# One-hots three groups ahead, a table copy for the second layer's first five groups, and the last chunk but one placed in the last eight groups

**Trace summary.** How to read it: one execution, slowest core, us unless ns; L and a number is a source line. 1 busy time by engine, 2 the same in 40 slices (tenths; PEclk the granted TensorE clock), 3 DMA queues, 4 the chain that set the end, 5 groups by cost and what they waited for, 6 DMA issues and landing times.

```text
span 2188.5 us, 32423 instructions
## 1 busy us (share of the span) xinstructions
PE 1435.1 (66%) x8234; PEld 1251.6 (57%) x8234; DVE 1707.4 (78%) x5100; ACT 946.0 (43%) x2187; POOL 1559.7 (71%) x1665
## 2 busy tenths in 40 slices
PE   5966566666667666766776667566666657666666
PEld 4655565655555555655556556555666556555565
DVE  8659888888878878787867777777777778777775
ACT  8324353444535353444454334344343535344344
POOL 4177777777777777777727777777777777777773
PEclk9879888787978788788888778878786878777788
DMA  2365445454444444444424444444444444444441
GB/s 87 109 179 172 145 144 154 132 151 134 140 131 130 140 134 133 134 142 134 132 68 134 133 134 134 139 126 137 134 133 131 138 134 129 134 134 139 125 138 57
DMA packets 123504, 289.29 MB, mean 132 GB/s; under 512 B 31524, under 2 KB 57056, under 8 KB 123328
## 3 DMA queue, kind: packets, MB, share of 16 engines
q0 software_dynamic: 77824, 212.31, 33.6%
q1 hardware_dynamic: 45504, 74.92, 10.5%
HBM read 275.44 MB, written 8.38 MB: 130 GB/s over the span
## 4 chain that ended last, share of the span: by engine, by line
POOL 46%; issue 21%; DVE 11%; PE 11%; ACT 5%; DMA 4%; SPq 1%; DVEq 1%; ACTq 0%
POOL kvr L789 46%; DVE agg L1709 4%; DMA kvr<-kv_table,srcidx 3%; PE bank L1068 3%; PE bank L1081 3%; DVE prod L1678 1%; ACT apart L1286 1%; PE bank L1025 1%; ACT onehotT L1290 1%; PE bank L804 1%; DVE onehot L1670 1%; DVE msg L1700 1%; PE bank L893 1%; SPq L658 1%; ACT L1245 1%
## 5 line engine op out<-in xcount | busy, mean ns | idle before, releaser
L789 POOL DMA_INDIRECT kvr<-kv_table,srcidx x1612 | 1529.6, 949 | 548.3 <-issue 482.5
L1068 PE MATMUL bank<-q,onehotT 128*128 x3320 | 611.2, 342 | 708.2 <-DVE prod L1678 449.0
L1068 PEld LDWEIGHTS bank<-q,onehotT 128*128 128x128 f32 x3320 | 520.9, 239 | 818.9 <-issue 817.8
L1081 PE MATMUL bank<-msg,onehot 128*128 128x136 f32 x3320 | 615.3, 345 | 2.0 <-DVE msg L1700 2.0
L1081 PEld LDWEIGHTS bank<-msg,onehot 128*128 128x128 f32 x3320 | 575.5, 253 | 3.9 <-DVE msg L1700 3.5
L1296 ACT ACTIVATE bank<-attc 128x32 f32<-128x32 f32 x404 | 81.2, 201 | 1140.0 <-DVE attc L1694 1139.4
L1709 DVE TENSOR_TENSOR agg<-agg,bank 128x136 f32 x1624 | 472.2, 291 | 53.8 <-PE bank L1081 48.3
L1678 DVE TENSOR_TENSOR prod<-kvr,bank 128x512 f32<-128x512 f32 x404 | 276.5, 684 | 277.0 <-DMA kvr<-kv_table,srcidx 236.8
L1286 ACT ACTIVATE apart<-relT,minus_p 128x512 bf16<-128x512 bf16 x416 | 293.8, 706 | 4.3 <-DMA relT<-rel_table 3.8
L1670 DVE TENSOR_TENSOR onehot<-bank,rel 128x512 f32<-128x512 f32 x416 | 283.1, 683 | 0.1
L1700 DVE TENSOR_TENSOR msg<-kvr,bank 128x512 f32<-128x512 f32 x404 | 274.6, 680 | 9.1 <-ACT bank L1296 9.0
(11 more groups left out here) (214 smaller groups left out, 854.5 us busy)
## 6 DMA issues: line engine op xcount, KB each, us to landing
relT<-rel_table SPq DMA_DIRECT2D x104, 512.0 KB, 4.5
kvr<-kv_table,srcidx POOLq DMA_INDIRECT x1612
loop_kv<-kv_table SPq DMA_DIRECT2D x25, 128.0 KB, 3.8
kv_table<-qkv SPq DMA_DIRECT2D x25, 128.0 KB, 3.4
kv_table<-onehot SPq DMA_DIRECT2D x8, 256.0 KB, 2.2
w<-weights SPq DMA_DIRECT2D x2, 840.0 KB, 7.9
loops<-x_in SPq DMA_DIRECT2D x5, 320.0 KB, 6.1
q<-qkv SPq DMA_DIRECT2D x25, 64.0 KB
```

What stands on the lines that cost most here:

```text
L789: pool.indirect_dma_start(kvr[:, n % RING, j, :], None, kv_table[l], bass.IndirectOffsetOnAxis(ap=srcidx[:, step:step + 1], axis=0)).then_ ...
L1068: mm = pe.matmul(bank[2][:, j * D:(j + 1) * D], onehotT[:, m % OHT, j, :], q[:, bass.ds(ranks[j + h], 1), :].rearrange("p a c -> p (a c)") ...
L1081: mm = pe.matmul(sum_ps(n, k), onehot[:, m % OH, j, :], msg[:, n % 2, j, :], start=(m, j) == of[0], stop=(m, j) == of[-1])
```

**Timings so far.**

| what | value |
|---|---|
| time, median of 3 runs (lowest, highest) | 2188.43 us (2187.24, 2188.88) |
| the profiled execution's own time; its span | 2190.46 us; 2188.5 us |
| GpSimd busy | 1559.7 us (71%); 1612 gathers of 949 ns |
| VectorE busy | 1707.4 us (78%) |
| TensorE busy, mean granted clock | 1435.1 us (66%), 0.805 of full |
| ScalarE busy | 946.0 us (43%) |
| chain that ended last, largest parts | GpSimd 46%, issue 21%, VectorE 11%, TensorE 11% |
| VectorE product, message, score sum, one-hot (128x512) | 684, 680, 678, 683 ns each |
| VectorE addition of one sum (128x136) | 291 ns each |

**Task.**

```python
for l in range(2):
    xn = layernorm(x, ln1_g[l], ln1_b[l])
    pos = xn @ Wpos[l] + bpos[l] + deg[:, None] * Wdeg[l][0] + bdeg[l]
    xp = xn + pos
    q, k, v = (xp @ W + b for W, b in ((Wq[l], bq[l]), (Wk[l], bk[l]), (Wv[l], bv[l])))
    att = clip(einsum('ehd,ehd->eh', q[dst], k[src]) / 4, -50, 50)     # per edge, 8 heads
    ex = exp(att - segment_max(att, dst)[dst])
    alpha = ex / segment_sum(ex, dst)[dst]
    x = x + segment_sum(v[src] * alpha, dst) @ Wo[l] + bo[l]
    x = x + gelu(layernorm(x, ln2_g[l], ln2_b[l]) @ W1[l] + b1[l]) @ W2[l] + b2[l]
```

**Modification.** The one-hots of ScalarE are made three groups ahead instead of two; VectorE adds the sums of the group before last after the scores, not around the message. In both layers the dense part of the last chunk but one moves into the last eight groups, at three places in a slot (PRE, MID, POST). A second table, early_table, gets every chunk but the last, whose rows are zero. The first five groups of the second layer gather from it; what is missing is added by a "patch": ScalarE makes one-hots of the sources that lie in the last two blocks (during the first layer, groups 114 to 138), TensorE multiplies them with the last chunk's keys and values, and VectorE adds the product to the gathered rows. Groups from the sixth on wait for the full table as before.

```diff
@@ -135,22 +135,41 @@
 
 
 LATE = NCH - 2
-LATE_DVE = {DVE_LN2: -5, DVE_Y: 1, DVE_LN1: 5, DVE_QKV: 12, DVE_SCORES: 13, DVE_LOOP: 15}
-LATE_PE = {PE_LN2: -4, PE_FF: -3, PE_FF + 1: -2, PE_Y: -1, PE_LN1: 5, PE_QKV: 9}
-LATE_ACT = {ACT_STD2: -6, ACT_LN2: -4, ACT_FF: -3, ACT_FF + 1: -2, ACT_STD1: 2, ACT_LN1: 5, ACT_Q: 13, ACT_LOOP: 14}
-LATE_SP = {SP_OUT: 6, SP_TABLE: 13}
-
-DVE_NEXT, ACT_NEXT = 6, (12, 16)
-
-
-def parts_at(s, late):
+PRE, MID, POST = range(3)
+LATE_DVE = {DVE_NORM: (-8, POST), DVE_O: (-7, MID), DVE_LN2: (-7, POST), DVE_Y: (-4, MID), DVE_LN1: (-4, POST), DVE_QKV: (-3, MID),
+            DVE_SCORES: (13, POST), DVE_LOOP: (15, POST)}
+LATE_PE = {PE_OUT: (-8, POST), PE_O: (-7, PRE), PE_LN2: (-7, POST), PE_FF: (-6, PRE), PE_FF + 1: (-6, POST), PE_Y: (-5, POST),
+           PE_LN1: (-4, POST), PE_QKV: (-3, PRE)}
+LATE_ACT = {ACT_OUT: (-8, POST), ACT_STD2: (-7, PRE), ACT_LN2: (-7, MID), ACT_FF: (-6, MID), ACT_FF + 1: (-6, POST), ACT_STD1: (-4, PRE),
+            ACT_LN1: (-4, MID), ACT_Q: (13, POST), ACT_LOOP: (14, POST)}
+LATE_SP = {SP_OUT: (-3, POST), SP_TABLE: (-3, POST)}
+
+
+EARLY = 5
+LAST_BLOCKS = range(CHUNKS[-1][0], BLOCKS)
+SP_PATCH, ACT_PATCH = -2, (0, 2)
+
+
+def patch_slot(g):
+
+    return 112 + 6 * g
+
+
+
+AHEAD = 3
+
+DVE_NEXT, ACT_NEXT = 6, (12, 14, 16)
+
+
+def parts_at(s, late, where=POST):
 
     for c in range(NCH) if s < GROUPS else reversed(range(NCH)):
         at = s - BASE[c]
-        if c == LATE:
-            moved = [part for part, slot in late.items() if BASE[-1] + slot == s]
-            at = moved[0] if moved else -1 if at in late else at
-        yield c, at
+        moved = [part for part, place in late.items() if c == LATE and place == (s - BASE[-1], where)]
+        for part in moved:
+            yield c, part
+        if where == POST and not moved:
+            yield c, -1 if c == LATE and at in late else at
 
 
 
@@ -261,6 +280,10 @@
                         use(phase, c, "p1", b)
                     elif at == PE_QKV + 1 and CHUNKS[c][1] == 3:
                         use(phase, c, "p2", a)
+        if phase < L:
+            for g in range(EARLY):
+                use(phase, g, "patch0", 1)
+                use(phase, g, "patch1", 3)
     return turns
 
 
...
@@ -407,6 +435,11 @@
         degT = xn[0:BLOCKS, 0, 0, :]
         kv_nat = [(0, 16, onehot[:].rearrange("p o g c -> p (o g c)")), (16, 24, kv_rest), (24, BLOCKS, xn[:, 1, :, :].rearrange("p b c -> p (b c)"))]
         q_nat = qkv[:].rearrange("p u b c -> p u (b c)")[:, :, 0:G * D].rearrange("p u (b c) -> p u b c", c=D)
+
+        srcT = patch[:, 4, :]
+
+        spare = (loop_kv[:].rearrange("p u b c -> p (u b c)"), loops[:].rearrange("p b c -> p (b c)"))
+        hot = [patch[:, k, :] for k in range(4)] + [t[:, k * G * P:(k + 1) * G * P] for t in spare for k in range(3)]
 
         s_x = [sem(f"s_x_in{k}") for k in range(X_LOADS)]
         s_last = sem("s_last")
...
@@ -636,6 +676,7 @@
 
             rel_rows(0)
             rel_rows(1)
+            sp.dma_start(src_table, step_src_f[:, 0:P]).then_inc(s_src_table, 16)
 
             table = kv_table[0].rearrange("(b p) c -> p b c", p=P)
             for i in KV_ORDER:
@@ -676,13 +717,30 @@
                     for j, r in enumerate(read_block_ranks(ENG.SP, b0, nb)):
                         sp.dma_start(x0[:, bass.ds(r, 1), :], by_block[:, b0 + j:b0 + j + 1, :]).then_inc(s_x0, 16)
 
+            def zero_last():
+
+                sp.wait_ge(s_const, CONSTS)
+                table = early_table.rearrange("(b p) (k h) -> p b k h", p=P, h=G * H)
+                for b in read_perm(ENG.SP, LAST_BLOCKS[0], len(LAST_BLOCKS)):
+                    sp.dma_start(table[:, bass.ds(b, 1), :, :].rearrange("p b k h -> p (b k) h"), zeros[:].unsqueeze(1).broadcast_to([P, KV // (G * H), G * H])).then_inc(s_zeroed, 16)
+
+            def load_sources(g):
+
+                sp.wait_ge(s_src_table, 16)
+                if g:
+                    sp.wait_ge(s_hot, g * len(LAST_BLOCKS))
+                sp.dma_start(srcT, src_table[row_of(g):row_of(g) + G, :].rearrange("(a s) e -> a (s e)", a=1).broadcast_to([P, G * P])).then_inc(s_srcT, 16)
+
             def store_table(l, c):
 
                 b0, nb = CHUNKS[c]
                 blocks = read_perm(ENG.SP, b0, nb)
                 table = kv_table[l].rearrange("(b p) c -> p b c", p=P)
+                early = early_table.rearrange("(b p) c -> p b c", p=P)
                 for j, b in enumerate(blocks):
                     sp.wait_ge(*read(l, c, f"p{j}"))
+                    if c < NCH - 1:
+                        sp.dma_start(early[:, bass.ds(b, 1), :], qkv[:, buffer(l, c), j:j + 1, D:3 * D]).then_inc(s_early[buffer(l, c)], 16)
                     sp.dma_start(table[:, bass.ds(b, 1), :], qkv[:, buffer(l, c), j:j + 1, D:3 * D]).then_inc(s_table[buffer(l, c)], 16)
 
             def store_out(c):
@@ -703,6 +761,10 @@
                             rel_rows(body)
                     if (l, s) == (0, 2 * BODY):
                         load_x0()
+                        zero_last()
+                    for g in range(EARLY):
+                        if l == 0 and s - patch_slot(g) == SP_PATCH:
+                            load_sources(g)
                     for c, at in parts_at(s, LATE_SP):
                         if l == 0 and s - loop1_slot(c) == SP_LOOP1:
                             load_loops(c)
@@ -779,14 +841,19 @@
                 if n == 0:
                     pool.wait_ge(s_first_table, 16 * len(KV_PAIRS))
                 elif g == 0:
+                    pool.wait_ge(s_zeroed, 16 * len(LAST_BLOCKS))
+                    for c in (NCH - 3, NCH - 2):
+                        pool.wait_ge(s_early[buffer(l, c)], stored(l, c))
+                elif l and g == EARLY:
                     for u in range(2):
                         c = NCH - 1 - u
                         pool.wait_ge(s_table[buffer(l, c)], stored(l, c))
+                table = early_table if l and g < EARLY else kv_table[l]
                 if n >= RING:
                     pool.wait_ge(s_msg, n - RING + 1)
                 for j in range(gathers(n)):
                     step = row_of(n, at_begin=True) + j
-                    pool.indirect_dma_start(kvr[:, n % RING, j, :], None, kv_table[l], bass.IndirectOffsetOnAxis(ap=srcidx[:, step:step + 1], axis=0)).then_inc(s_kv[n % RING], 16)
+                    pool.indirect_dma_start(kvr[:, n % RING, j, :], None, table, bass.IndirectOffsetOnAxis(ap=srcidx[:, step:step + 1], axis=0)).then_inc(s_kv[n % RING], 16)
 
         @program.tensor
         def _(pe):
...
@@ -1069,6 +1136,22 @@
                                        q[:, bass.ds(ranks[j + h], 1), :].rearrange("p a c -> p (a c)"), start=h == 0, stop=h == len(hots(n)) - 1)
                 mm.then_inc(s_qe, 1)
 
+            def edge_patch(n):
+
+                l, g = step_of(n)
+                c = NCH - 1
+                for k in range(len(LAST_BLOCKS)):
+                    pe.wait_ge(*read(l, c, f"p{k}"))
+                pe.wait_ge(s_hot, (g + 1) * len(LAST_BLOCKS))
+                for half in range(2):
+                    claim(l, g, f"patch{half}")
+                    for j in range(2 * half, 2 * half + 2):
+                        o = use(l, g, f"patch{half}")[:, j % 2 * KV:(j % 2 + 1) * KV]
+                        for k, b in enumerate(LAST_BLOCKS):
+                            rows = min(P, N - b * P)
+                            mm = pe.matmul(o, hot[g * len(LAST_BLOCKS) + k][0:rows, j * P:(j + 1) * P], qkv[0:rows, buffer(l, c), k, D:3 * D], start=k == 0, stop=k == len(LAST_BLOCKS) - 1)
+                    mm.then_inc(full(l, g, f"patch{half}")[0], 1)
+
             def edge_sum(n):
 
                 pe.wait_ge(s_msg, n + 1)
@@ -1085,6 +1168,7 @@
             pe.wait_ge(s_degR, 1)
             for l in range(L):
                 if l:
+                    edge_patch(l * GROUPS)
                     pe.wait_ge(s_q, l * NCH)
                 else:
                     for u in range(2):
@@ -1092,8 +1176,11 @@
                 edge_q(l * GROUPS)
                 for s in range(SLOTS):
                     n = l * GROUPS + s
+                    dense_parts(l + 1, s, PRE)
                     if s + 1 < GROUPS:
                         edge_q(n + 1)
+                    if l and s + 1 < EARLY:
+                        edge_patch(n + 1)
                     if 1 <= s <= GROUPS:
                         edge_sum(n - 1)
                     dense_parts(l + 1, s)
...
@@ -1289,6 +1376,20 @@
                         act.wait_ge(s_qe, group_of(m - OHT) + 1)
                     act.activation(onehotT[:, m % OHT, :, :].rearrange("p j e -> p (j e)"), apart[:], ACT.Relu, bias=1.0, scale=-1.0).then_inc(s_ohT, 1)
 
+            def patch_onehot(g, k):
+
+                m = g * len(LAST_BLOCKS) + k
+                act.wait_ge(s_srcT, 16 * (g + 1))
+                if m:
+                    act.wait_ge(s_hot, m)
+                else:
```

(66 more changed lines are left out.)

**Outcome.** The edit hardly moved the run time (+0.35%).

The changed kernel took 2195.6 us (median of 8 runs, 2192.2 to 2198.1) against 2187.84 us (8 runs) for the kernel before on the same chip: ratio 1.0035, 95% interval 1.0024 to 1.0046. It is slower by about 8 us, where 2169 us was forecast. The profiled execution took 2195.45 us, its span is 2193.7 us.

What follows compares the result with a forecast made beforehand. GpSimd's gathers were taken to bound the kernel, 5.0 us a group; 25 us of gathers moved into the gap, minus 7 us of later waits, left 18 us and a forecast of 2169 us, range 2161 to 2179.

Steps and rivals of the forecast that it cites:

- The 20 gathers, 25.0 us: Between the layers: five groups' gathers run inside the 36.0 us GpSimd wait, from the early copy; gross gain 25.0 us.
- The patch, taken as 2.1 to 3.8 us of TensorE a group: First five groups of layer two: eight 256-column matmuls each, 2.1 us fast, 3.8 slow; GpSimd's next waits about 7 us.
- L1012 ... x4, 1.03 us: Profile row behind the patch's price: four matmuls took 1.03 us, so eight were priced at 2.1 us.
- the 7.5 of the forecast: Layer two's start: a patched group, with patch, additions, queries and sums, takes about 7.5 us, not 5.0.
- The new place called "even": Layer ends: last chunk's chain loses some 2 us of interleaved work; last eight groups gain some 3 us of VectorE; even.
- The full table where it was: Between the layers: the gross gain of 25.0 us holds if the full table lands when it did, gathers resuming at 1150.98.
- The end of layer two called unchanged: End of layer two: the change leaves the end unchanged, with no gain or loss counted.
- One-hots ahead and sums behind the scores, 1 to 2 us: VectorE's new order may take 1 or 2 us of the 9.8 that gathers wait for messages.
- The way to slower: Stalls of some 10 us in each layer's last eight groups, patched groups at 11 us: about 2194 us; slower 0.04.

**Why the prediction was wrong.**

The forecast was 2169 us, faster by 19. The kernel came out 8 us slower: 2195.6 us, ratio 1.0035 (1.0024 to 1.0046).

**Main cause.** The first five groups of layer two did get their gathers early, but two prices ate more than that brought. The patch cost 18.9 us: without its matmuls on TensorE and its additions on VectorE the kernel took 2176.7 us. The new place of the last chunk but one cost 10.9 us: with the new order of one-hots and sums alone the kernel took 2187.9 us, with the place as well 2198.8. The early gathers brought 22.1 us (2198.8 to 2176.7). The sum is 22.1 - 18.9 - 10.9 + 0.2, a loss of 7.5 us; measured 7.8.

**The 20 gathers, 25.0 us, that were to run in the 36 us without gathers between the layers: right.** With the patch's work left out, the waits for the two tables fell from 44.6 to 19.6 us, by exactly 25.0. The last gather started 24.6 us earlier (2165.0 to 2140.4), of which the time kept 22.1; the missing 2 to 3 us lie after the last gather (31.8 us to the end, then 34.4) and were not isolated.

**The patch, taken as 2.1 to 3.8 us of TensorE a group and 7 us of lost time in all: wrong, and the largest error.** The step that failed is the reading of a row. "L1012 ... x4, 1.03 us" was taken for four matmuls of 256 columns. In this trace a float32 matmul has two records, so it was two: the hidden layer has 9 chunks x 4 parts x 2 layers = 72 matmuls in the code, and the page before counts 144:

```profile
L1012 PE MATMUL bank<-xnT,w 128*128 128x384 f32 (+1 forms) x144 | 57.5, 532 | 0.7 <-ACT xnT L1223 0.7
```

The eight matmuls that a patch has in the code are sixteen rows. They took 9.11 us in the first group, at a granted clock of 0.50, and 4.99 and 5.88 in the next two. Windows of the changed kernel (length, busy us with instructions of TensorE, weight loads, VectorE, ScalarE, GpSimd; granted clock; DMA share, GB/s):

```profile
1157.00:1167.00 10.00, 10.00 (x21) 4.60 (x20) 4.64 (x15) 4.88 (x9) 6.34 (x7) 0.50 0.43 96
...
1170.00:1210.00 40.00, 37.18 (x198) 25.67 (x197) 24.16 (x57) 12.40 (x25) 15.54 (x18) 0.94 0.27 82
```

TensorE is busy 37.18 of 40 us in the patched groups, nearly at full clock: patch, queries and sums of one group add up to its 9.05 us, not the 7.5 of the forecast. VectorE stands and waits for the patch, here in the third group:

```profile
1186.47 0.69 DVE L1789 TENSOR_TENSOR kvr<-kvr,bank 128x512 f32<-128x512 f32 x1 [3.52 <-PE bank L1152]
...
1188.91 0.69 DVE L1789 TENSOR_TENSOR kvr<-kvr,bank 128x512 f32<-128x512 f32 x1 [1.75 <-PE bank L1152]
```

So the clock is not the point, the number of matmuls is. GpSimd, eight groups ahead at most, waited 20.5 us for buffers instead of 7. With exactly the eight rows a group that the forecast had priced, the kernel took 2180.8 us and GpSimd waited 5.0 us: the patch then costs 4.1 us. The second eight rows cost 14.8 us. That the price is not linear fits the buffers, which hold three groups beyond the five that are filled early: steps of 5.5 to 6.4 us nearly fit into that slack, steps of 9.05 do not. The count is not all of it. A row of the half patch took 0.24 us (1.89 / 8), one of the whole patch 0.31 (4.99 / 16), both at full clock. The whole patch alternates between the full block and the last one of 53 rows and adds two products into one result, the half patch does neither; which of these costs the 0.07 us was not tried.

The duration of such a matmul, though not its two rows, can be held against a page. The Trainium skill, "FP8 and Floating Point Precision", section "TensorE Precision Notes", says that true FP32 takes four passes through the array. By that rule a matmul of 256 columns would take 4 x 256 / 2.4 GHz = 0.43 us, an estimate, and a patch 3.4 us. The traces have 4.99 / 8 = 0.62 us in the whole change and 1.89 / 4 = 0.47 us with half of the matmuls at a granted clock of 1.00, so the estimate lies below both, and the measurement decides.

**The new place called "even": wrong, 10.9 us.** The forecast set 3 us of added VectorE work in the last eight groups against 2 us saved in the last chunk's chain, the dense work that leads to the full table. The added work came, but it brought as much waiting with it, and nothing was saved. Windows over the last groups of layer one, from the product of group 196 to that of group 201, before and then after:

```profile
1096.50:1121.50 25.00, 14.76 (x85) 13.13 (x85) 19.56 (x63) 10.28 (x24) 14.19 (x15) 0.84 0.38 110
```

```profile
1096.90:1129.50 32.60, 23.27 (x120) 17.76 (x120) 23.42 (x73) 16.71 (x32) 11.41 (x13) 0.79 0.31 96
```

VectorE has 3.9 us more work (the forecast's 3), but also 3.7 us more idle time (9.2 against 5.4). The work stands inside a group, in front of that group's score sum, so VectorE waits in order for TensorE's dense matmuls while its own next step is ready. Timeline of the changed kernel:

```profile
1121.43 0.69 DVE L1800 TENSOR_TENSOR prod<-kvr,bank 128x512 f32<-128x512 f32 x1 [0.49 <-DVE xn L1640]
...
1122.76 1.65 PE L1046 MATMUL bank<-w,xnT 128*128 128x384 f32 x2
...
1124.45 0.61 DVE L1680 SCALAR_TENSOR_TENSOR qkv<-u_deg,deg,bank 128x384 f32<-128x384 f32 x1 [1.74 <-PE bank L1046]
...
1126.45 0.61 DVE L1680 SCALAR_TENSOR_TENSOR qkv<-u_deg,deg,bank 128x384 f32<-128x384 f32 x1 [1.39 <-PE bank L1046]
...
1126.99 0.68 DVE L1805 TENSOR_REDUCE att<-prod 128x32 f32<-128x512 f32 x1
...
1129.41 0.42 DVE L1800 TENSOR_TENSOR prod<-kvr,bank 128x256 f32<-128x256 f32 x1
```

The product is done at 1122.12 us, its score sum starts at 1126.99. Nor did the last chunk's chain get shorter: from the end of the last sum to the first gather of the full table it took 21.7 us before (1129.3 to 1150.98) and 22.6 us with the change (1136.2 to 1158.84). Part of this is the clock. The dense work that had filled the gap between the layers was gone from it, and from 1129 to 1159 us the granted clock was 0.63 against 0.76 before; it was 0.77 with the old place and the new order, 0.61 with the new place. In the Trainium skill, "TensorE: Matmul & The Clock Gate", section "What's actually happening", the half clock is the default and activity lifts it; the four numbers fit that. The same two records of the output projection, before and then after:

```profile
1131.49 0.49 PE L1004 MATMUL bank<-w,xnT 128*128 128x128 f32 x2 [0.30 <-ACT xnT L1220]
```

```profile
1138.62 0.80 PE L1071 MATMUL bank<-w,xnT 128*128 128x128 f32 x2 [0.25 <-ACT xnT L1307]
```

Which single part of the new place costs most was not tried.

**The full table where it was: wrong.** The forecast had the five groups run inside the gap with the full table at its old time, and had no term for when the early copy would be stored. The early gathers waited 17.8 us for it, started at 1129.80 us and ended at 1154.5, past the old table time of 1150.98. That cost nothing only because the full table came 7.9 us late, at 1158.84.

**The end of layer two called unchanged: wrong by about 2 us.** From the start of the last gather to the end of the span it took 30.2 us before and 32.1 with the change. With the new place but no second table it was 31.8, so this is part of the new place's 10.9 us.

**One-hots ahead and sums behind the scores, 1 to 2 us: not there.** Alone they gave 2187.9 against 2188.1 us, ratio 0.9995 (0.9985 to 1.0005). VectorE's busy time rose from 1707.4 to 1765.1 us by them, and the time did not.

**The way to slower was named, with the wrong weight and mostly other causes.** The forecast put stalls of 10 us in each of the two layers and patched groups slowed to 11 us by the low clock together at 2194 us, and gave slower a chance of 0.04. Measured were 10.9 us for the new place in both layers together, and steps of 9.05 us at nearly full clock, from twice the matmuls. That its 2194 us lies near the measured 2195.6 is luck. A price that was too low by more than a factor of two, taken from one row and not held against the code, made a slower kernel look unlikely.

**What to carry to other kernels.**

Before a row is used as the price of one instruction, count how many rows one instruction of the code makes: here a float32 matmul makes two, and the patch took 4.99 us of TensorE where 2.1 was forecast. Work done to fill a hole is free only while the engine that does it stays below the pace of the stream behind: compare its new step (9.05 us) with the stream's (5.0 us) and count the buffers that cover the difference. Dense work that is put between two steps of a tight group costs its waits as well as its duration (3.7 us of waits beside 3.9 us of work here), since the group's next step stands behind it in program order.

**What the runs showed of the hardware that was not expected.**

A float32 matmul leaves two rows in this profile (72 in the code, x144). TensorE's patch of the same sixteen rows took 9.11 us at a granted clock of 0.50 and 4.99 us at full clock, a factor of 1.8. With the dense matmuls moved out of the gap between the layers, the granted clock of what stayed there was lower (0.76 to 0.63), and the chain in the gap did not get shorter when its neighbour left (21.7 to 22.6 us). A sum of VectorE (128x136) that stands between two longer instructions takes 0.20 to 0.22 us from its start to that of the next instruction (602.12 to 602.32 us in the kernel before); of two sums one behind the other the second starts 0.43 us after the first (603.57 to 604.00 with the change), so the new order makes the same sums dearer. The indirect gathers kept their 946 ns (median) beside all of this, from either table.
